# Start of a four-layer graph kernel: two groups of weight loads, and layer 2's preparation moved behind the first turn

### What is the reference?

```python
h = max(layernorm(x), 0); x = x + L0(h, adj)   # 8-head attention under adj | adj.T | eye, then relu feed-forward 256-1024-256, both with layer norms
h = max(layernorm(x), 0); x = x + L1(h, adj)   # relu(h @ W_upd + mean over neighbours of h @ W_msg + bias)
h = max(layernorm(x), 0); x = x + L2(h, adj)   # 4-head attention whose scores are a sum of two per-node terms by edge type, leaky relu, softmax, layer norm by head
h = max(layernorm(x), 0); x = x + L3(h, adj)   # 8-head attention under adj > 0, output projection
```

### Which lines change?

The weight transfers are asked for in two groups with a semaphore each. The first has `wqkv0`, `cols`, two of the eleven rows of `rows`, and `wo0` (1289 KB); the sync engine waits until they have landed, and then asks for the other nine transfers (5288 KB). All engines begin their turns when the first group has landed. Layer 2's preparation stands in a function of each engine, called behind turn 1; it works in stage C's PSUM banks, and `w2t` is loaded to `z["D"]`. The call of the sync engine's `go` that stood first in its loop, with `i` = -1, is now made ahead of the weights; the loop goes on from `i` = 0 behind them.

```diff
-        w2t_s = pT["A"][:, 0]
+        w2t_s = z["D"][:]
...
         @block.sync
-            for dst, src in ((wqkv_s["A"], wqkv0), (wo_s["A"], wo0), (w1_s, w1), (w2_s, w2), (wl1_s, wl1),
-                             (w2t_s, w2t), (ablk_s, ablk), (wqkv_s["D"], wqkv3), (wo_s["D"], wo3)):
-                sp.dma_start(dst[:] if dst is not w2t_s else dst, src.rearrange("(t p) n -> p t n", p=P)).then_inc(weights_loaded, 16)
-            sp.dma_start(wl2_s[:, :, 0:D], wl2.rearrange("(t p) n -> p t n", p=P)).then_inc(weights_loaded, 16)
-            sp.dma_start(rows_s[:], rows).then_inc(weights_loaded, 16)
-            sp.dma_start(cols_s[:], cols).then_inc(weights_loaded, 16)
...
-            for i in range(min(LAGS) - 1, LOOP.start * UNROLLED):
+            def weights(dst, src, loaded):
+                sp.dma_start(dst, src.rearrange("(t p) n -> p t n", p=P)).then_inc(loaded, 16)
+
+            go((0, min(LAGS) - 1))
+            weights(wqkv_s["A"][:], wqkv0, weights_of_A)
+            sp.dma_start(cols_s[:], cols).then_inc(weights_of_A, 16)
+            sp.dma_start(rows_s[:, 0:2], rows[:, 0:2]).then_inc(weights_of_A, 16)
+            weights(wo_s["A"][:], wo0, weights_of_A)
+            sp.wait_ge(weights_of_A, 16 * 4)
+            weights(w2t_s, w2t, weights_loaded)
+            weights(ablk_s[:], ablk, weights_loaded)
+            weights(wl2_s[:, :, 0:D], wl2, weights_loaded)
+            sp.dma_start(rows_s[:, 2:], rows[:, 2:]).then_inc(weights_loaded, 16)
+            for dst, src in ((w1_s, w1), (w2_s, w2), (wl1_s, wl1), (wqkv_s["D"], wqkv3), (wo_s["D"], wo3)):
+                weights(dst[:], src, weights_loaded)
+            for i in range(min(LAGS), LOOP.start * UNROLLED):
                 go((0, i))
...
         @block.scalar
-            act.wait_ge(weights_loaded, 16 * 12)
-            act.wait_ge(wa_psum, 1)
+            act.wait_ge(weights_of_A, 16 * 4)
             act.wait_ge(consts_set, 5)
-            wa = bank["A"][0]
...
+            def prepare_rest():
+                act.wait_ge(weights_loaded, 16 * 9)
+                act.wait_ge(wa_psum, 1)
+                wa = bank["C"][0]
...
-            for turn in OPENING:
+            for turn in OPENING[:2]:
+                go(turn)
+            prepare_rest()
+            for turn in OPENING[2:]:
                 go(turn)
...
         @block.tensor
-            pe.wait_ge(weights_loaded, 16 * 12)
+            pe.wait_ge(weights_of_A, 16 * 4)
             pe.wait_ge(eye_ready, 4)
-            for d in range(KT):
+
+            def prepare_rest():
+                pe.wait_ge(weights_loaded, 16 * 9)
+                for d in range(KT):
+                    for k in range(KT):
+                        m = mm(bank["C"][0][:, d, 0:EC], w2t_s[:, k, d * P:(d + 1) * P], ablk_s[:, k, :], k == 0, k == KT - 1)
+                m.then_inc(wa_psum, 1)
+                pe.wait_ge(bias_wide, KT)
                 for k in range(KT):
-                    m = mm(bank["A"][0][:, d, 0:EC], w2t_s[:, k, d * P:(d + 1) * P], ablk_s[:, k, :], k == 0, k == KT - 1)
...
+                    m = nc.tensor.transpose(bank["C"][1][:, 0, k * P:(k + 1) * P], z["C"][:, k, 0:P], ident[:])
+                m.then_inc(wa_psum, 1)
+                pe.wait_ge(wa_ready, 1 + 2 * KT)
+                pe.wait_ge(ones_set, 6)
...
         @block.vector
-            dve.wait_ge(weights_loaded, 16 * 12)
...
+            def prepare_rest():
+                dve.wait_ge(weights_loaded, 16 * 9)
+                for k in range(KT):
+                    V.tensor_copy(z["C"][:, k, 0:P], col("l2_bias", k).broadcast_to([P, P])).then_inc(bias_wide, 1)
...
+                dve.wait_ge(wa_ready, 1 + 2 * KT)
```

More of the change, by code:

```diff
@@ L171, in build @@
         weights_loaded = ctx.enter_context(nc.semaphore("weights_loaded"))
+        weights_of_A = ctx.enter_context(nc.semaphore("weights_of_A"))
         consts_set = ctx.enter_context(nc.semaphore("consts_set"))
@@ L177, in build @@
         wa_psum = ctx.enter_context(nc.semaphore("wa_psum"))
+        lnb2_ready = ctx.enter_context(nc.semaphore("lnb2_ready"))
         wa_ready = ctx.enter_context(nc.semaphore("wa_ready"))
@@ L312, in _ @@
                                         base=t * P, pattern=[[-1, N]], channel_multiplier=1).then_inc(eye_ready, 1)
-            pool.wait_ge(weights_loaded, 16 * 12)
-            nc.gpsimd.tensor_tensor(lnb2[:], row("ln1_b"), row("b2"), ALU.add).then_inc(eye_ready, 1)
-            pool.wait_ge(eye_ready, 5)
+            pool.wait_ge(eye_ready, 4)
+            pool.wait_ge(weights_of_A, 16 * 4)
+            def prepare_rest():
+                pool.wait_ge(weights_loaded, 16 * 9)
+                nc.gpsimd.tensor_tensor(lnb2[:], row("ln1_b"), row("b2"), ALU.add).then_inc(lnb2_ready, 1)
+                pool.wait_ge(lnb2_ready, 1)
             def go(turn):
@@ L383, in _ @@
         def _(act):
-            act.wait_ge(weights_loaded, 16 * 12)
-            act.wait_ge(wa_psum, 1)
+            act.wait_ge(weights_of_A, 16 * 4)
             act.wait_ge(consts_set, 5)
-            wa = bank["A"][0]
[L388 to L394, removed]
+            def prepare_rest():
[3 more added lines that the diff above has]
+                for k in range(KT):
+                    to = wl2_s[:, k, D:].rearrange("p (r u e) -> p r u e", r=2, u=2)
+                    nc.scalar.activation(to[:, :, :, 0:TYPES], wa[:, k, ES:EC].rearrange("p (u r t) -> p r u t", r=2, u=2), ACT.Copy).then_inc(wa_ready, 1)
+                    nc.scalar.activation(to[:, :, :, TYPES:], wa[:, k, 0:ES].rearrange("p (u r t) -> p r u t", r=2, u=2), ACT.Copy).then_inc(wa_ready, 1)
+                act.wait_ge(wa_psum, 2)
+                nc.scalar.activation(l2_bias[:], bank["C"][1][:, 0, :], ACT.Copy).then_inc(wa_ready, 1)
+                act.wait_ge(ones_set, 6)
             def go(turn):
@@ L478, in mm @@
                 return nc.tensor.matmul(o, lhsT, rhs, start=start, stop=stop, **k)
-            pe.wait_ge(weights_loaded, 16 * 12)
+            pe.wait_ge(weights_of_A, 16 * 4)
             pe.wait_ge(eye_ready, 4)
-            for d in range(KT):
-                for k in range(KT):
-                    m = mm(bank["A"][0][:, d, 0:EC], w2t_s[:, k, d * P:(d + 1) * P], ablk_s[:, k, :], k == 0, k == KT - 1)
[L485 to L491, removed]
+            def prepare_rest():
[5 more added lines that the diff above has]
+                pe.wait_ge(bias_wide, KT)
+                for k in range(KT):
+                    m = nc.tensor.transpose(bank["C"][1][:, 0, k * P:(k + 1) * P], z["C"][:, k, 0:P], ident[:])
+                m.then_inc(wa_psum, 1)
+                pe.wait_ge(wa_ready, 1 + 2 * KT)
+                pe.wait_ge(ones_set, 6)
             def apart(s1, p1, s2, p2):
@@ L698, in _, with prepare_rest @@
             V.memset(hm[:], 1.0).then_inc(ones_set, 1)
-            dve.wait_ge(weights_loaded, 16 * 12)
[L700 to L709, removed]
+            dve.wait_ge(eye_ready, 4)
+            dve.wait_ge(weights_of_A, 16 * 4)
+            def prepare_rest():
+                dve.wait_ge(weights_loaded, 16 * 9)
+                for k in range(KT):
+                    V.tensor_copy(z["C"][:, k, 0:P], col("l2_bias", k).broadcast_to([P, P])).then_inc(bias_wide, 1)
+                for u in range(2):
+                    V.tensor_reduce(unit[:, u:u + 1], ident[:].rearrange("p (h d) -> p h d", d=HD)[:, :, 2 * TYPES * u:2 * TYPES * u + 1], AX.XY, ALU.add)\
+                        .then_inc(ones_set, 1)
+                dve.wait_ge(ones_set, 4)
+                for u in range(2):
+                    V.tensor_copy(one_row[:, u, :], unit[:, u:u + 1].broadcast_to([P, P])).then_inc(ones_set, 1)
+                dve.wait_ge(wa_ready, 1 + 2 * KT)
             def normalise_from(s, name):
```

### What does the profiler show before the change?

The page is one execution under the profiler, slowest core; times in us unless marked ns, Lnnn a source line. Parts: engine busy times, 40 slices in busy tenths (PEclk is TensorE's granted clock), DMA queues, the critical chain, the costliest instruction groups (busy, mean ns, idle before and its releaser), DMA issues.

```text
span 4342.1 us, 103198 instructions
## 1 busy us (share of the span) xinstructions
PE 4155.1 (96%) x27658; PEld 3235.6 (75%) x27658; DVE 3410.6 (79%) x13896; ACT 2802.9 (65%) x8326; POOL 1025.8 (24%) x974
## 2 busy tenths in 40 slices
PE   5899999999999999999999999999999999999976
PEld 4677777777777777777777777777777777777754
DVE  2588888888888888888888888888888888878863
ACT  2466766766766666666666666666676676666653
POOL 1222222222222222222222222222222222222210
PEclk7899999999999999999999999999999999999996
DMA  2010110110110110110110110110110110011000
GB/s 82 28 33 21 33 36 22 33 36 21 33 36 21 34 36 21 34 36 22 35 34 21 35 34 21 36 33 22 35 33 22 36 34 27 30 34 33 23 17 7
DMA packets 126374, 132.45 MB, mean 31 GB/s; under 512 B 7744, under 2 KB 124480, under 8 KB 125504
## 3 DMA queue, kind: packets, MB, share of 16 engines
q1 hardware_dynamic: 125632, 124.20, 8.9%
HBM read 107.40 MB, written 16.78 MB: 29 GB/s over the span
## 4 chain that ended last, share of the span: by engine, by line
PE 69%; DVE 14%; issue 10%; ACT 4%; DVEq 1%; POOL 1%; DMA 0%; SPq 0%; ACTq 0%; POOLq 0%
PE bank_B L478 24%; PE bank_A L478 14%; PE bank_D L478 11%; PE bank_C L478 6%; PE bank_D L577 4%; PE bank_A L577 3%; DVE pT_C L796 3%; DVE pr_D L780 2%; PE bank_C L577 1%; PE bank_B L518 1%; ACT pr_D L437 1%; DVE pr_C L845 1%; DVE pr_A L780 1%; PE bank_D L518 1%; DVE st_B L724 1%
## 5 line engine op out<-in xcount | busy, mean ns | idle before, releaser
L437 ACT ACTIVATE pr_A<-pr_A,nmax_A 128x256 f32<-128x256 f32 x1024 | 509.0, 505 | 2.3 <-DVE nmax_A L780 2.3
L437 ACT ACTIVATE pr_D<-pr_D,nmax_D 128x256 f32<-128x256 f32 x1024 | 507.4, 502 | 4.5 <-DVE nmax_D L780 4.5
L478 PE MATMUL bank_B<-hT_B,w_s 128*128 128x256 f32 x2048 | 493.6, 384 | 0.0
L780 DVE CUSTOM_DVE_ANT_0 pr_A<-bank_A,mask_A 128x256 f32<-128x256 f32 x1024 | 381.2, 419 | 142.5 <-PE bank_A L478 142.5
L478 PE MATMUL bank_B<-w_s,ffT 128*128 128x256 f32 x2048 | 490.1, 382 | 0.4 <-DVE ffT L877 0.4
L478 PEld LDWEIGHTS bank_B<-w_s,ffT 128*128 128x128 f32 x2048 | 379.0, 190 | 77.1 <-issue 25.4
L780 DVE CUSTOM_DVE_ANT_0 pr_D<-bank_D,mask_D 128x256 f32<-128x256 f32 x1024 | 379.8, 417 | 69.6 <-PE bank_D L478 36.3
L478 PEld LDWEIGHTS bank_B<-hT_B,w_s 128*128 128x128 f32 x2048 | 371.1, 191 | 62.1 <-issue 21.5
L442 ACT ACTIVATE pT_A<-bank_A 128x512 f32<-128x512 f32 x512 | 297.0, 594 | 184.2 <-PE bank_A L577 177.9
L442 ACT ACTIVATE pT_D<-bank_D 128x512 f32<-128x512 f32 x512 | 302.2, 590 | 91.7 <-PE bank_D L577 91.7
L437 ACT ACTIVATE pr_C<-pr_C,nmax_C 128x256 f32<-128x256 f32 x512 | 255.2, 502 | 154.1 <-DVE nmax_C L845 153.0
(11 more groups left out here) (165 smaller groups left out, 9745.6 us busy)
## 6 DMA issues: line engine op xcount, KB each, us to landing
adji_A<-adj SPq DMA_DIRECT2D x64, 256.0 KB, 2.8
xin_A<-x SPq DMA_DIRECT2D x64, 256.0 KB, 3.0
adji_B<-adj SPq DMA_DIRECT2D x64, 256.0 KB, 3.7
xin_B<-x SPq DMA_DIRECT2D x64, 256.0 KB, 3.7
adji_C<-adj SPq DMA_DIRECT2D x64, 256.0 KB, 3.9
adji_D<-adj SPq DMA_DIRECT2D x64, 256.0 KB, 3.9
out<-xo SPq DMA_DIRECT2D x64, 256.0 KB, 2.2
w_s<-w SPq DMA_DIRECT2D x2, 1024.0 KB, 8.2
```

The source lines that it names most:

```text
L437: nc.scalar.activation(pr[s][:, h % GROUP, t, :], pr[s][:, h % GROUP, t, :], ACT.Exp, scale=-1.0, bias=nmax[s][:, h, t:t + 1], accum_out=r ...
L478: return nc.tensor.matmul(o, lhsT, rhs, start=start, stop=stop, **k)
L780: V.tensor_tensor_reduce(pr[s][:, h % GROUP, t, :], b[h % 2][:, t, :], mask[s][:, t, :], -1.0, HUGE, ALU.add, ALU.min, nmax[s][:, h, t:t + ...
```

### What were the times without the change?

| what | value |
|---|---|
| time, three runs | 4334.1, 4342.36, 4343.22 us |
| time, median | 4342.36 us |
| the profiled execution, own time | 4343.85 us |
| its span in the trace | 4342.1 us |
| PE / DVE / ACT / POOL busy | 96% / 79% / 65% / 24% of the span |
| chain that ended last | PE 69%, DVE 14%, issue 10%, ACT 4% |
| DMA, whole span | 132.45 MB, mean 31 GB/s |

### What was predicted before the run?

The prediction took PE to be busy nearly all the time in the loop, which the change leaves alone. At the start, -0.5 us and +2 to +2.5 us summed to +2 us (0.05%): 4344.5 us, between 4337 and 4351 us.

### Did it help?

The kernel needs nearly the same time, 0.16% more.

The changed kernel takes 4347.14 us (median of 20 runs, 4340.69 to 4353.62), the kernel before 4340.60 us (median of 20 runs beside them). The ratio is 1.0016 with a 95% interval of 1.0009 to 1.0023: some 7 us slower, and within 0.2% by the middle of the interval. The profiled execution spans 4347.4 us, against 4342.1 us before.

The account below looks back on a forecast made before the run.

Parts of the forecast that it names:

- Graph 0 stays behind the weights: At the start: the call moved to the front has i = -1 and loads nothing, so the first statistics wait for graph 0's transfer.
- The gap in the loads: In the weight loads: the sync engine's wait adds 2 to 3 us; features land at 24 to 25 us, statistics -0.5 us.
- The preparation on the chain: Between graph 0's last addition and graph 1's first statistics: layer 2's preparation, 0.69 us of it hidden, adds 2 to 2.5 us.
- The loop behind it keeps its work: Behind the first 75 us: the loop, with PE busy nearly all the time, keeps its work; the change acts on the start only.

### Why was the prediction right in its range and wrong in one of its steps?

The prediction gave 4344.5 us, 2 us or 0.05% above the kernel before, in a range of 4337 to 4351 us, with no change beyond 0.2% as the likeliest case. Measured were 4347.14 us and a ratio of 1.0016 (1.0009 to 1.0023). The range held; the loss is some 7 us in place of 2. That the time itself came out only 2.6 us from the forecast is in part luck: the forecast was added to a median of three runs, 4342.36 us, while the kernel before took 4340.60 us beside the changed one, and a range of 14 us had room for a term that the prediction didn't have.

**The main cause.** The change wins nothing because graph 0 is still asked for behind all weights, and it loses because its preparation stands on the chain (2 us), its split loads leave a hole (0.4 us net), and the loop behind the start, in which no step was changed, takes 4 to 6 us longer. That loop is timed here from graph 4's to graph 60's start of `rstd_A`, a step of layer 0's layer norm, 56 turns later. These are the starts of layer 0's `rstd_A` on POOL in the traces, in us:

| graph | before, two traces | changed, two traces | before with two fulfilled waits | changed, graph 0 asked for first |
|---|---|---|---|---|
| 0 | 26.73, 26.66 | 27.25, 27.36 | 26.61 | 11.04 |
| 1 | 76.05, 76.01 | 78.53, 78.84 | 75.88 | 61.05 |
| 4 | 253.85, 251.35 | 257.95, 252.78 | 249.24 | 240.34 |
| 60 | 3881.44, 3880.69 | 3889.45, 3888.10 | 3886.42 | 3876.35 |
| 4 to 60 | 3627.6, 3629.3 | 3631.5, 3635.3 | 3637.2 | 3636.0 |

**Graph 0 stays behind the weights: right.** The prediction read from the indices that the call moved to the front loads nothing. The timeline shows graph 0's features asked for at 15.91 us and the first statistics of its layer norm waiting for them until 25.69 us. With the index set so that graph 0 is asked for first, the statistics began at 9.48 us, and the kernel took 4337.18 us against 4346.73 us for the kernel before on that chip (ratio 0.9981, 0.9972 to 0.9990). For that case the prediction had a gain of some 15 us; it is 8 to 10 us against the kernel before, and 12 to 15 us against the changed kernel, which has the same later costs (12 and 13 us at graph 60 in the traces, 0.35% by the two ratios).

**The gap in the loads: right in kind, somewhat small.** The prediction had graph 0's features land at 24 to 25 us, behind a gap that the sync engine's wait puts into the loads, and the statistics start 0.5 us earlier than before. They came 0.42 us later. Without the sync engine's wait between the two groups of weights they came 3.07 us earlier than in the changed kernel; 2 to 3 us had been estimated.

**The preparation on the chain: right.** 2 to 2.5 us were predicted for layer 2's preparation between graph 0's last addition and graph 1's first statistics. From graph 0's to graph 1's `rstd_A` 1.96 us more is measured (2.48 us at graph 1, of which 0.52 us was there at graph 0), and 2.13 us in the second pair of traces.

**"The loop behind it keeps its work": the step that failed.** The work is the same, the time is not. The prediction took an unchanged list of steps for an unchanged time, and had no term for the loop. With two long fulfilled waits placed ahead of the loop on PE, ACT and DVE and nothing else changed, the kernel before took 4350.11 us against 4344.73 us (ratio 1.0012, 1.0003 to 1.0021), and its loop 3637.2 us against 3629.3 us. By the medians that is 5.4 us, as much as the changed kernel loses on that chip (4350.17 us), and the same row of the profile shows it in both: DVE's `qT_D`, which makes layer 3's queries ready, waits 0.3 us in each of the 14 rounds of the loop for no data, and PE's next scores wait 0.7 us in place of 0.4 us for DVE, 0.35 us in each round of some 259 us. Over 14 rounds that makes 4.9 us, of the 6.0 us by which the changed kernel's loop was longer on the same chip. What the two kernels share is DVE's stream: it has one instruction more ahead of the loop in both (24126 in all in place of 24125), while PE's 33477 (without the matmuls) are as many in the changed kernel as before.

The loop also took back what moving the preparation under the loads had won: graph 1's statistics came at 75.85 us in place of 77.07 us, and the kernel still took 4352.97 us against 4346.73 us before, with a loop of 3638.8 us. There `qT_D` waited 0.2 us a round, and PE's wait behind it was 2.9 us longer than in the kernel before, so that this row is not the whole of the longer loop; the rest is open. With the preparation on the chain, the longer loop is also why the right order of loads kept only 8 to 10 us of its 16 us lead over the kernel before.

What this wait is at bottom was not settled. The profile calls it issue: DVE waits for nothing that it shows. That one more instruction ahead of the loop brings it is shown by the two fulfilled waits. That it is DVE's instruction, and so the place of DVE's loop in its stream, follows from the counts: all five traces with one more on DVE (the one with the two waits, two of the changed kernel, and one each with graph 0 asked for first and without the wait between the groups) have the 0.3 us, whether PE has one more or not and whether the start is 16 us earlier or not. No run moved DVE alone, and that the cause is the fetching of instructions is argued, not shown. The Trainium skill, "Runtime: NRT & Kernel Launch", section "Instruction fetch mechanics", says that an engine's instructions are refilled in blocks of 256, that crossing a block's edge is mostly hidden, and that a taken branch to a place outside the current two blocks stalls until that place is fetched. A block's edge that falls on another instruction of the loop would fit these rows; no run here shows where the edges lie.

**What stays uncertain.** Between graphs 1 and 4 the two traces of the changed kernel differ by 5.5 us, and those of the kernel before by 2.5 us. TensorE's granted clock differs there from execution to execution; that this is the whole reason is not shown. From 180 to 200 us the windows of the changed kernel's two traces (columns: PE, its weight loads, DVE, ACT and POOL busy, granted clock, DMA share, GB/s) are, first trace first:

```profile
180.00:200.00 20.00, 17.32 (x80) 12.92 (x81) 12.18 (x40) 9.70 (x25) 4.05 (x4) 0.70 0.09 28
```

```profile
180.00:200.00 20.00, 16.99 (x101) 13.80 (x102) 15.34 (x50) 10.37 (x28) 6.14 (x6) 1.00 0.25 81
```

At 0.70 the clock was at its lower level, 1.2 GHz, for part of the stretch, at 1.00 at 2.4 GHz throughout. So executions of one kernel can lie 2.5 to 5.5 us apart there, and the parts of the 7 us can't be fixed closer than that from single traces.

### What carries over to other kernels?

Before a gain from loading something first is counted, follow the index that the moved call is made with, and look in the trace for when that transfer is asked for: here one index was worth some 12 to 15 us, and without it the rest of the change lost 7 us. An edit ahead of a long loop can change the loop's time with no step of it changed; time the kernel with a few idle instructions in the same place before a difference of 0.1 to 0.2% is put down to the edit's purpose.

### What did the runs show of the hardware that was not expected?

- Two fulfilled waits on three engines, which made one instruction more on each, ahead of a loop of fourteen rounds made the kernel 5.4 us slower by the medians (ratio 1.0012, 1.0003 to 1.0021) and the loop 7.8 us longer in the one trace of each (3629.3 to 3637.2 us), with a wait of 0.3 us in front of one DVE instruction in every round.
- At the loop's own turning point DVE stood 33.1 us in 13 rounds and PE 25.6 us, for nothing that the profile shows, in the kernel before too: 2.5 and 2.0 us each time, as this list of waits of the kernel before has it (300 to 3880 us).

```profile
DVE pr_D L780 <- issue: 33.1, 13, 2.7
...
PE bank_D L577 <- issue: 25.6, 13, 2.4
```

- Most of a lead at the start reached the end: with graph 0 asked for first an execution was 16.2 us ahead of the changed kernel at graph 0 and 13.1 us at graph 60. Against the kernel before, whose loop is shorter, the same lead shrank from 15.7 to 5.1 us.
